# Joining stages of a fused transformer layer on one core: the prologue runs inside cross-attention, the feed-forward inside grouped attention's block, and the maxima contract one row more

### Which function is being tuned?

```python
# 1 cross-attention: 16 heads, latent width 32, 1601 context keys per batch
C_q = Q @ Wq_d; C_kv = K @ Wkv_d                      # (8,64,64), (8,1601,32)
scores = einsum('bnhl,bkl->bhnk', (C_q @ W_qk).reshape(b, n, 16, 32), C_kv) / sqrt(32)
x = x + einsum('bhnk,bkhd->bnhd', softmax(scores), (C_kv @ Wv_u).reshape(b, nkv, 16, 32))
# 2 grouped attention: 32 heads, 8 key/value heads of 128; 512 cached keys + 64 new ones of batch 0
x = x + softmax(q @ k_full / sqrt(128)) @ v_full @ wo.T
# 3 feed-forward, 1792 wide, each weight W = base + mean(|w - base|) * sign(w - base)
x = x + (silu(h @ W1.T) * (h @ W3.T)) @ W2.T
```

### What does the change do?

- The two prologue blocks are gone: their work runs in the block of cross-attention, in buffers laid over the sums of probabilities. Tile 0 of x is loaded, normed, turned and made into queries alone; the first context is loaded in four pieces; the keys of batch 0 are compressed next. Compression of batch 1 and the queries of tiles 1 to 3 are put between the first 16 maxima. The low parts of the queries of those tiles are formed on GpSimd from a copy that ScalarE makes.
- The sums of |w - base| move one batch later, so that the last batch has them too.
- The products of the maxima contract 97 rows; row 97 of the queries is zero until the shift is written.
- The last head of grouped attention, its outputs, the norm and the feed-forward are one block. Chunk 0 of the feed-forward weights is prepared in the last heads; each tile of x is normed when its output is added, and the first two chunks' gate products are taken in halves of 256 tokens. The norm's scaling moves from VectorE to ScalarE.

```diff
+    def over(self, name, shape, dt, old, skip=0):
+        return self.nc.alloc_sbuf_tensor_at(name, shape, dt, offset=self.address[old] + skip)
...
+    def tile_variance(self, dve, j):
+        dve.bn_stats(self.stats[:, j, :], self.core.x[:, j, :]).then_inc(self.s_stats, 1)
+        dve.wait_ge(self.s_stats, j + 1)
+        dve.bn_aggr(self.mean_var[:, j, :], self.stats[:, j, :]).then_inc(self.s_agg, 1)
+        dve.wait_ge(self.s_agg, j + 1)
+        dve.tensor_scalar(self.rstd[:, j:j + 1], self.mean_var[:, j, 1:2], EPS, None, ALU.add).then_inc(self.s_var, 1)
...
+    def tile_offset(self, dve, j):
+        dve.wait_ge(self.s_root, j + 1)
+        dve.reciprocal(self.rstd[:, j:j + 1], self.rstd[:, j:j + 1]).then_inc(self.s_rstd, 1)
+        dve.wait_ge(self.s_rstd, j + 1)
+        dve.tensor_scalar(self.offset[:, j:j + 1], self.mean_var[:, j, 0:1], self.rstd[:, j:j + 1], -1.0,
+                          ALU.mult, ALU.mult).then_inc(self.s_offset, 1)
+    def tile_scale(self, act, j):
+        act.wait_ge(self.s_offset, j + 1)
+        act.activation(self.normed[:, j, :], self.core.x[:, j, :], ACT.Identity, bias=self.offset[:, j:j + 1],
+                       scale=self.rstd[:, j:j + 1]).then_inc(self.s_norm, 1)
...
             def place_keys(b):
 
+                wait(sp, s_sb, HALVES * (b - 2))
                 sp.wait_ge(s_chi, b + 1)
+                place_part(sp, b, 0, c_high)
+                if b > 0:
+                    place_part(sp, b, 2 * LKV, c_high)
                 sp.wait_ge(s_clo, b + 1)
-                wait(sp, s_sb, HALVES * (b - 2))
-                for row, part in ((0, c_high), (LKV, c_low), (2 * LKV, c_high)):
-                    for g in range(GROUPS):
-                        sp.dma_start(c_t[row:row + LKV, b % 3, g * MAIN:(g + 1) * MAIN].bitcast(F32),
-                                     part[g * LKV:(g + 1) * LKV, 0:MAIN].bitcast(F32)).then_inc(s_ct, 16)
-                    sp.dma_start(c_t[row:row + LKV, b % 3, FULL * P:NCTX].bitcast(F32),
-                                 part[0:LKV, MAIN:C_WIDTH].bitcast(F32)).then_inc(s_ct, 16)
+                place_part(sp, b, LKV, c_low)
+            x = arg["x"].rearrange("b n e -> (b n) e")
+            def load_x(j):
+                sp.dma_start(core.x[:, j, :], x[j * P:(j + 1) * P, :]).then_inc(s_in[j], 16)
+            load_x(0)
+            sp.dma_start(wq_d[:, :, :], arg["Wq_d"].rearrange("(c p) q -> p c q", p=P)).then_inc(s_wq, 16)
+            qk = arg["W_qk"].rearrange("q (h l) -> q h l", h=XH)
+            for r in range(2):
+                sp.dma_start(w_qk[:, :, r, :], qk).then_inc(s_wq, 16)
+            sp.dma_start(w["wkv_d"][:, :, :], arg["Wkv_d"].rearrange("(c p) l -> p c l", p=P)).then_inc(s_wkv, 16)
+            load_first_context(core, ctx_t, sp, s_ctx0)
+            for j in range(1, TT):
+                load_x(j)
+            load_context(core, ctx_t, sp, 1, 1)
+            place_keys(0)
+            sp.wait_ge(s_zero, 2)
+            for base in (0, LKV):
+                sp.dma_start(wv_u[base:base + LKV, :, 0:XHD],
+                             arg["Wv_u"].rearrange("l (h d) -> l h d", h=XH)).then_inc(s_wv, 16)
+            sp.dma_start(index[:, :], arg["block_idx"].rearrange("(a k) -> a k", a=1)).then_inc(s_idx, 16)
+            sp.wait_ge(s_c, 1)
+            load_context(core, ctx_t, sp, 2, 0)
             for i in range(3):
                 load_pieces(0, i)
-            sp.dma_start(index[:, :], arg["block_idx"].rearrange("(a k) -> a k", a=1)).then_inc(s_idx, 16)
-            for b in range(BATCH):
+            place_keys(1)
+            sp.wait_ge(s_c, 2)
+            load_context(core, ctx_t, sp, 3, 1)
+            for b in range(2, BATCH):
...
+            pool.wait_ge(norm.s_norm, 1)
+            pool.memset(wv_u[:, :, :], 0.0).then_inc(s_zero, 1)
+            pool.wait_ge(s_zero, 2)
+            for n, base in enumerate((2 * LKV, 3 * LKV)):
+                pool.wait_ge(s_mask, 3 + n)
+                pool.memset(wv_u[base:base + 1, :, XHD:XHD + 1], 1.0).then_inc(s_mask, 1)
+            pool.wait_ge(s_mask, 5)
+            pool.memset(max_row[:, :, :], 0.0).then_inc(s_rest, 1)
+            pool.wait_ge(s_rest, 2)
+            pool.memset(c_t[0:SHIFT, :, NCTX:KT * P].bitcast(F32), 0.0).then_inc(s_rest, 1)
+            pool.wait_ge(s_rest, 3)
+            pool.memset(c_t[SHIFT:STACK, :, :].bitcast(F32), 1.0).then_inc(s_rest, 1)
+            pool.wait_ge(s_rest, 4)
+            pool.memset(q_t[SHIFT:STACK, :, :, :].bitcast(F32), 0.0).then_inc(s_rest, 1)
+            pool.wait_ge(s_rest, 5)
+            compressed_low(0)
+            compressed_low(1)
+            pool.wait_ge(s_clo, 2)
+            for j in range(1, TT):
+                pool.wait_ge(s_qhi, 2 * j + 2)
+                pool.wait_ge(s_qraw, j)
+                for odd in range(2):
+                    pool.tensor_tensor(query_rows(j, odd, 2 * LKV, SHIFT), query_copy(j, odd),
+                                       query_rows(j, odd, 0, LKV), ALU.subtract).then_inc(s_qlo[1], 1)
...
-                                   q_t[0:SHIFT, b, 2 * qt:2 * qt + 2, :].rearrange("p h n -> p (h n)"),
-                                   c_t[0:SHIFT, b % 3, at:at + PIECE_KEYS], start=True, stop=True)
+                                   q_t[0:STACK, b, 2 * qt:2 * qt + 2, :].rearrange("p h n -> p (h n)"),
+                                   c_t[0:STACK, b % 3, at:at + PIECE_KEYS], start=True, stop=True)
...
+            pe.wait_ge(s_mask, 1)
+            norm.tile_turn(pe, 0)
+            latent_queries(0)
+            queries(0)
+            pe.wait_ge(s_wkv, 16)
+            compress(0)
+            natural(0)
+            for j in range(1, TT):
+                norm.tile_turn(pe, j)
+            latent_queries(1)
             for i in range(MAXIMA):
                 max_scores(0, i)
+                if i == 1:
+                    compress(1)
+                if i == 3:
+                    natural(1)
+                if i in QUERIES_AT:
+                    queries(QUERIES_AT[i])
             turn_max(0)
+            pe.wait_ge(s_qhi, 2 * TT)
+            pe.wait_ge(s_qlo[1], 2 * (TT - 1))
+            pe.wait_ge(s_wv, 32)
...
+            norm.tile_root(act, 0)
+            norm.tile_exact(act, 0)
+            latent_copied(0)
+            queries_high(0)
             compressed(0)
             compressed_high(0)
+            act.wait_ge(s_chi, 1)
+            place_part(act, 0, 2 * LKV, c_high)
+            norm.rest_root(act)
+            for j in range(1, TT):
+                norm.tile_exact(act, j)
+            latent_copied(1)
+            act.wait_ge(s_rest, 1)
+            act.activation(warm[:, :], ones[:, 0:1], ACT.Exp)
             compressed(1)
             compressed_high(1)
-            for i in range(3):
-                abs_sum(0, i)
+            for j in range(1, TT):
+                queries_high(j)
+                queries_copied(j)
...
-                    if t == ABS_AT and b + 1 < BATCH:
-                        abs_sum(b + 1, 0)
+                    if t == ABS_AT:
+                        abs_sum(b, 0)
                     if t == 2 and b == 0:
                         compressed(2)
                         compressed_high(2)
-                if b + 1 < BATCH:
-                    abs_sum(b + 1, 1)
-                    abs_sum(b + 1, 2)
+                abs_sum(b, 1)
+                abs_sum(b, 2)
...
+            dve.wait_ge(s_in[0], 16)
+            norm.tile_variance(dve, 0)
+            norm.tile_normalise(dve, 0)
+            for odd in range(2):
+                dve.wait_ge(s_qhi, odd + 1)
+                dve.tensor_tensor(query_rows(0, odd, 2 * LKV, SHIFT), query_bank(0, odd, LKV),
+                                  query_rows(0, odd, 0, LKV), ALU.subtract).then_inc(s_qlo[0], 1)
+            rope_matrix()
+            for j in range(1, TT):
+                dve.wait_ge(s_in[j], 16)
+            norm.rest_variance(dve)
+            norm.rest_normalise(dve)
             place_values(0)
-            place_values(1)
             for i in range(MAXIMA):
                 take_max(0, i)
+                if i == 3:
+                    place_values(1)
...
+            for c in range(1, CH):
+                if c < SLOTS:
+                    sp.wait_ge(s["s"], TT * NH)
+                elif c == SLOTS:
+                    sp.wait_ge(s_wl, 3)
+                else:
+                    sp.wait_ge(s_quant, 3 * (c - SLOTS + 1))
+                load_ffn_weights(core, raw[c % SLOTS], s_raw[c % SLOTS], sp, c)
...
+            for qt in range(TT):
+                turn_last(qt)
+            pe.wait_ge(s["wol"], REP * NKV)
+            output_part(0, range(0, 2))
+            mix(NH - 1)
+            output_part(0, range(2, 3))
+            output_part(1, range(0, 3))
+            output_part(0, range(3, 4))
+            output_part(1, range(3, 4))
+            output_part(2, range(REP))
+            norm.tile_turn(pe, 0)
```

(134 more changed lines are left out.)

580 lines of the change are left out of this document (335 added, 245 removed).

### What does the profiler show before the change?

The page is one execution under the profiler, slowest core; times in us unless marked ns, Lnnn a source line. Parts: engine busy times, 40 slices in busy tenths (PEclk is TensorE's granted clock), DMA queues, the critical chain, the costliest instruction groups (busy, mean ns, idle before and its releaser), DMA issues. The chain is left out here.

```text
span 974.6 us, 15256 instructions
## 1 busy us (share of the span) xinstructions
PE 900.9 (92%) x5298; PEld 653.6 (67%) x5298; DVE 618.2 (63%) x994; ACT 508.8 (52%) x995; POOL 402.8 (41%) x264
## 2 busy tenths in 40 slices
PE   4868999999998879999999999999999997599997
PEld 2334455545453658888888888888888886488886
DVE  3453567656671538767577675757757575688883
ACT  2315666666665546636365463645636364355551
POOL 3025778777876024323234232333323231344430
PEclk9857999999999889999999999999999999799999
DMA  9374765642440721111010110101101000465521
GB/s 331 128 257 185 276 258 210 241 157 96 153 143 2 259 76 44 45 33 49 20 51 22 43 43 22 43 22 43 43 22 43 12 1 1 153 206 201 194 90 43
DMA packets 46178, 103.70 MB, mean 106 GB/s; under 512 B 11314, under 2 KB 16434, under 8 KB 45106
## 3 DMA queue, kind: packets, MB, share of 16 engines
q1 hardware_dynamic: 44754, 102.94, 30.8%
q10 hardware_dynamic: 1376, 0.13, 0.2%
HBM read 97.08 MB, written 1.05 MB: 101 GB/s over the span
## 5 line engine op out<-in xcount | busy, mean ns | idle before, releaser
L1336 POOL TENSOR_TENSOR head_probs<-head_probs,inverse_den 128x576 f32<-128x576 f32 x128 | 147.0, 1148 | 298.3 <-DVE inverse_den L1267 298.2
L813 DVE TENSOR_REDUCE max_part<-psum 128x1 f32<-128x804 f32 x128 | 120.9, 989 | 57.7 <-PE psum L618 57.7
L745 ACT ACTIVATE probs<-psum 128x512 f32<-128x512 f32 (+1 forms) x208 | 107.9, 601 | 51.8 <-PE psum L639 47.4
L1214 ACT ACTIVATE head_probs<-psum,neg_max 128x576 f32<-128x576 f32 x128 | 94.6, 739 | 76.6 <-PE psum L1105 43.0
L536 POOL TENSOR_TENSOR prob_sums<-probs 128x1024 f32<-128x1024 f32 x48 | 114.4, 2389 | 26.2 <-PE psum L669 14.0
L1280 DVE TENSOR_REDUCE neg_max<-psum 128x1 f32<-128x576 f32 x128 | 96.1, 754 | 36.2 <-PE psum L1089 28.2
L1260 DVE TENSOR_TENSOR probs_t_low<-psum,probs_t_high 128x512 fp32r<-128x512 f32 x128 | 87.5, 684 | 9.0 <-ACT probs_t_high L1220 7.9
L618 PE MATMUL psum<-c_t,q_t 96*128 96x402 f32 x256 | 80.2, 402 | 11.7 <-DMA c_t<-c_high 7.3
L1089 PE MATMUL psum<-k_high,query_t_high 128*128 (+1 forms) x256 | 84.1, 329 | 5.0 <-DVE query_t_low L1245 2.9
L618 PEld LDWEIGHTS psum<-c_t,q_t 96*128 96x128 f32 x256 | 47.0, 206 | 58.0 <-DVE max_part L813 30.7
L1104 PE MATMUL psum<-ident,head_probs 128*128 128x128 f32 x512 | 78.3, 275 | 5.7 <-DVE mixed_t_low L1305 3.9
(11 more groups left out here) (160 smaller groups left out, 1914.4 us busy)
## 6 DMA issues: line engine op xcount, KB each, us to landing
cache<-in_ctx_dram SPq DMA_DIRECT2D x4, 3202.0 KB, 11.5
ctx_t_odd<-in_ctx_dram SPq DMA_DIRECT2D x4, 3202.0 KB, 11.4
w_raw<-in_L_ffn_w_dram SPq DMA_DIRECT2D x24, 448.0 KB, 5.1
w_raw<-in_L_ffn_mean_w_dram SPq DMA_DIRECT2D x24, 448.0 KB, 6.1
ffn_raw<-in_L_ffn_w_dram SPq DMA_DIRECT2D x42, 256.0 KB, 3.8
ffn_raw<-in_L_ffn_mean_w_dram SPq DMA_DIRECT2D x42, 256.0 KB, 4.1
wq_nat<-in_L_attn_wq_dram SPq DMA_DIRECT2D x32, 256.0 KB, 2.7
wo_nat<-in_L_attn_wo_dram SPq DMA_DIRECT2D x32, 256.0 KB, 2.6
```

The lines of the kernel that those rows point to most:

```text
L745: act.activation(prob_buffer(b, t)[0:rows, half * BANK:(half + 1) * BANK], psum[0:rows, n % SCORE_BANKS, :], ACT.Exp, scale=XSCALE).then_i ...
L813: dve.tensor_reduce(max_part[:, qt, pair:pair + 1], psum[:, bank:bank + 2, 0:PIECE_KEYS], AX.XY, ALU.max).then_inc(s_max, 1)
L1214: act.activation(probs[:, qt, :].rearrange("p (a k) -> p a k", a=2), psum[:, 2 * (qt % 2):2 * (qt % 2) + 2, 0:HALF], ACT.Exp, bias=neg_max ...
L1336: pool.tensor_tensor(probs[:, qt, :], probs[:, qt, :], rden[:, qt:qt + 1].to_broadcast([P, KEYS]), ALU.mult).then_inc(s["norm"], 1)
```

### How fast was the old version?

| | before |
|---|---|
| median of 3 runs | 978.36 us |
| the profiled execution, its own time | 976.39 us |
| its span in the profile | 974.6 us |
| TensorE matmul busy | 900.9 us (92%) |
| TensorE weight load busy | 653.6 us (67%) |
| VectorE busy | 618.2 us (63%) |
| ScalarE busy | 508.8 us (52%) |
| GpSimd busy | 402.8 us (41%) |
| granted TensorE clock, mean | 0.964 |
| products of the maxima (L618), 96 rows, 402 columns | 256, 80.2 us, 402 ns each |
| memset of one row of c_t, 4992 elements (L258) | 4.3 us |

### What happened to the run time?

The kernel now needs 3.0% less time.

| | before | changed |
|---|---|---|
| median of 4 runs each | 977.18 us (974.94 to 979.28) | 947.88 us (944.95 to 949.82) |
| ratio, 95% interval | | 0.9698 [0.9662, 0.9734] |
| span of the profiled execution | 974.6 us | 946.9 us |
| granted TensorE clock, mean | 0.964 | 0.971 |

What follows compares the result with a forecast made beforehand. The prediction took TensorE to bound the kernel, with holes at the two places where stages are joined. Front 14, end 17 and maxima rows 4 us sum to 35 us, so 943 us, range 924 to 961 us.

Steps and rivals of the forecast that it cites:

- 14 us for the front: Start of the kernel up to the first maxima and scores: net gain of 14 us from an earlier start, less work given back.
- 4 us for the row added to the maxima: Maxima over 97 rows: 4 us allowed for fewer hindered weight loads, columns and passes unchanged; an estimate no row carries.
- 17 us for the end: Last head through feed-forward: net gain of 17 us as nearly all idle time and the low clock's cost go.
- 10.7 us of idle TensorE: From 830 to 860 us: 10.7 us idle, 9.1 us of it waits for the norm and first low weights; nearly all goes.
- 4 us for the lower clock: Second window between 830 and 860 us: runs at clock 0.66, worth about 4 us more.
- Having chunk 0 ready: End: with norm by tile and gate products in halves, chunk 0 ready should remove nearly all idle time and clock loss there.
- the preparation of chunk 1: End: may delay the last mixed head; in the strongest contrary case it stalls the outputs, giving 983 us (slower: 0.04).
- 25 us for an earlier start of the first maxima: Front: maxima start 25 us earlier than near 55 us, the first context needing only tile 0 and small weights ahead.
- 8 us for work now put between them: Maxima phase: queries of three tiles and compression of batch 1 stretch it by about 8 us at half clock.
- 3 us for the sums of the last batch: Last batch of cross-attention, where ScalarE sets the pace: the sums moved there cost about 3 us.
- The estimate for the keys: Front: first context landed by 16 us, compressed by 20, stacked behind the second context in the queue near 30.
- GpSimd's low parts: Front: may hold the first scores; with GpSimd's memsets, part of the strongest contrary case, 983 us (slower: 0.04).

### Why the time came out in the forecast's range, and which of its terms were too large

**The main cause.** The kernel went from 977.18 to 947.88 us because TensorE waits less at the two joints between stages. Of the 27.7 us between the profiled spans (974.6 and 946.9 us), 21.4 us are idle time of TensorE that is gone; the rest is less busy time, at a mean granted clock of 0.971 instead of 0.964. 17.7 us were won in the last heads of grouped attention and behind them, and 10.0 us ahead of it, where the first scores come 11.9 us earlier. With the changed end alone and the front as before, the kernel took 957.45 us against 974.66 on the same chip, a ratio of 0.9835 [0.98, 0.987], and its time from grouped attention's last full output product (the start of the last run of 48 output products ahead of the last head, 767.7 us before and 757.7 us in the changed kernel) to the end was 189.2 us, as in the changed kernel; before it is 206.9 us. The forecast was 943 us, in a range of 924 to 961 us: 14 us for the front, 4 us for the row added to the maxima and 17 us for the end, 35 us in all. The medians differ by 29.3 us; the profiles show 10, 0 and 17.7.

**The end, forecast 17 us: 17.7.** The forecast counted 10.7 us of idle TensorE between 830 and 860 us, 4 us for the lower clock, and a few more around the last head's mix. Of the idle time 2.3 us is left. From the start of the last output product to the first gate product it is 15.2 us before (835.4 to 850.5) and 2.0 us now (823.7 to 825.6), 13.2 us less; the last output product starts 1.7 us earlier behind the last full one (67.7 against 65.9 us), although two tiles are now turned among the outputs, 0.9 us each; the feed-forward from its first gate product takes 121.3 us instead of 124.1. The clock has 1.7 us in the first eight gate products, which took 3.5 us at 1.2 GHz before instead of 1.9, and 2 us in the turning of the normed tiles: 16 turns took 3.7 us at a granted clock of 0.50, and four now take 0.4 us of TensorE's time, so that 16 would take 1.7 us, an estimate from these rows. Together that is near the 4 us of the forecast. Before:

```profile
841.86 3.68 PE L157 MATMUL psum<-ident,norm_normed 128*128 128x128 f32 x16 [4.15 <-DVE norm_normed L146]
```

The parts are uneven. With the first two chunks' gate products taken over all 512 tokens, after the norm of the last tile, and nothing else changed, the kernel took 955.12 us, and the time from the last full output product to the end grew by 6.1 to 7.4 us (196.6 against 189.2 to 190.5 us in five executions with the halves), 2.6 us of it by the clock. Scaling the first two chunks of weights only after the last tile's norm as well gave 956.40 us and added 1.6 us. What is left to the kernel before, 8.7 us, belongs to the norm by tile, the missing barrier, the last head's order and the product for the mean of |w - base|, which before stood between the outputs and the norm (1.6 us of waiting, 0.35 us of work); these were not taken apart. Having chunk 0 ready, which the forecast named first, shows as a small part. But it was tried only without the halves, and single executions of one end block differ by 1.3 us. With the halves, TensorE takes the first gate product at 825.6 us; with the weights scaled late it came at 832.7 us. How much late weights would cost with the halves in place was not tried. The forecast feared that the preparation of chunk 1 delays the last mixed head; without it the last output product came 0.5 to 1.5 us earlier.

**The clock here.** With the gate products taken whole, the granted clock is 1.00 until TensorE has idled from 825 to 829 us and again from 830 us, 0.54 from 830 to 831 us, and 0.50 until about 837 us, although TensorE works without a gap from 831.4 us; with the halves it stays at 1.00. The Trainium skill, TensorE: Matmul & The Clock Gate, section "What's actually happening", says that "the default state is throttled, and activity releases the throttle". By that rule filled gaps are worth more than their length, and the trace agrees here: waits of 3.8 and 1.4 us, where the halves leave one of 1.6 us, and 2.6 us of clock on top.

**The front, forecast 14 us: 10.** The forecast took 25 us for an earlier start of the first maxima, less 8 us for work now put between them and 3 us for the sums of the last batch. The term that missed most is the first: the first maxima were to start 25 us earlier, near 30 us, when the keys are stacked; they started 21.1 us earlier, at 34.1 us. The estimate for the keys was right (the last stacking DMA is issued at 26.4 us and lands 3.4 us later); what it left out is TensorE itself. TensorE stood idle 5.3 us for the norm of tiles 1 to 3, because VectorE built the rotary matrix first (2.7 us) and ScalarE issued five DMAs, 4.3 us, ahead of the square root. The variance was ready at 22.2 us and the issues ended at 24.2 us, so it was they that held the root last. The clock fell to 0.50 in that wait, and the latent queries of these tiles took 5.4 us. With the norm moved ahead of both, the first maxima started at 30.4 us, the span was 942.7 us, 4.2 us less, and the median 944.59 us, 4.0 us below a kernel that differs from the changed one only by the row of the maxima, on the same chip.

**What the front gives back, forecast 8 us: 9.1.** From the first maxima to the first scores it is 22.2 us before and 31.3 us now. Compression of batch 1 and the queries of three tiles are in there, and the stage runs at 1.2 GHz from about 45 us on although TensorE is busy 17.5 of 21 us in the window from 50 to 71 us. One set of queries takes 2.05 us at the full clock and 3.78 at half. Then 1.3 us come back that the forecast missed, all of it by the end of the next compression. 0.5 us of it lies in the first scores, where before the load of the exponential's table (1.28 us on ScalarE) stood between the shift row and the first exponential; it is now behind the latent queries. 0.8 us is the clock, which returns earlier in that compression. TensorE's timelines, before and then changed:

```profile
82.15 4.68 PE L580 MATMUL psum<-cache,wkv_d 128*32 128x384 f32 x32
```

```profile
69.75 3.84 PE L637 MATMUL psum<-cache,wkv_d 128*32 128x384 f32 x32
```

GpSimd's low parts, which the forecast feared might hold the first scores, ended at 64.6 us and the scores started at 65.4, released by the shift row: they held nothing, with 0.8 us to spare.

**The sums in the last batch, forecast 3 us: 1.0.** In the last batch of cross-attention the lead over the kernel before falls from 13.2 to 10.9 us. With the last eighth of the sums left out, the one wait that they cause went, 1.0 us. The other 1.2 us is two groups of products near 284 us that ran at 1.2 GHz in the changed kernel, and without these sums too, but not before. The last 0.9 us of the front's lead went between there and the last full output product. 0.7 us of it lies ahead of the first head's scores, where the product for the mean of |w - base| and its coefficient now stand: the scores start 2.1 us after the end of the query products instead of 1.4. The forecast had no term for this move. TensorE's timelines, before and then changed:

```profile
356.51 0.40 PE L1089 MATMUL psum<-k_high,query_t_high 128*128 128x288 f32 x1 [1.41 <-DVE query_t_low L1245]
```

```profile
344.13 0.42 PE L1440 MATMUL psum<-abs_total,ones 128*128 128x3 f32 x2
346.41 0.40 PE L1311 MATMUL psum<-k_high,query_t_high 128*128 128x288 f32 x1 [1.86 <-DVE coeff L1714]
```

**The row added to the maxima, forecast 4 us: nothing.** The forecast allowed 4 us for weight loads that would be held up less with 97 rows. This step had no row of the profile behind it, and it was wrong: no run shows the term. With 96 rows again the span was 947.0 us against 946.9, a weight load 188 ns either way, and a product 349 against 348 ns. The Trainium skill, TensorE: Matmul & The Clock Gate, section "Step-by-step: what each phase is for", says of the weight load that "row count K doesn't matter here"; the durations agree.

### What carries over to other kernels?

When stages are joined, ask of each engine's queue what stands ahead of the one small operation that the next stage waits for: here five DMA issues and a rotary matrix ahead of a square root of 0.2 us cost 4 us of the span. Work that is cut so that its first half needs only the tiles that are ready fills a wait at almost no price (at the full clock, 24 products of 256 columns took 2.88 us, 12 of 512 take 2.72) and keeps the clock up as well. What a step is worth depends on the steps beside it: taken out behind another step, early preparation of the weights showed 1.6 us, hardly more than the 1.3 us by which single executions of one end block differ. Take such steps out in both orders before one of them is called small.

### What did the runs show of the hardware?

- The same instructions lost the full clock in different places. The products of the first queries in grouped attention ran at 1.2 GHz in the changed kernel, and at 2.4 in the kernel whose maxima contract 96 rows again, whose first head's scores came at 344.0 us instead of 346.4; both reached the last full output product within 0.6 us of each other. A difference of 2 us between two points of single traces is therefore weak evidence by itself. The kernel with the front as before reached this product 3.0 us earlier than before did.
- A DMA issue takes its engine's time: 4.3 us for five on ScalarE's queue, here ahead of the square root.
- VectorE's step that scales a chunk was held while GpSimd worked. Three such steps take 2.07 us alone; in the kernel whose first two chunks of weights were scaled late, three took 5.31 us from 841.90 us, while GpSimd's difference ran for 3.89 us from 842.11 us. Timelines of GpSimd and VectorE:

```profile
842.11 3.89 POOL L1776 TENSOR_TENSOR ffn_quant<-ffn_raw 128x1536 f32<-128x1536 f32 x1 [12.02 <-DMA ffn_raw<-in_L_ffn_mean_w_dram]
```

```profile
841.90 5.31 DVE L1686 SCALAR_TENSOR_TENSOR ffn_quant<-ffn_quant,coeff,ffn_raw 128x512 f32<-128x512 f32 x3
```

  The Trainium skill, GPSIMD Engine Reference, section 1, Specifications, calls GpSimd's SBUF interfaces shared with VectorE, with contention for VectorE instructions with two SBUF inputs, which these are; the trace agrees.
- The same is seen ahead of the norm in the changed kernel. VectorE's first two steps of the rotary matrix took 1.92 and 1.78 us and ended when GpSimd had cleared one row of the queries, an operation of 6.92 us that ended at 19.05 us. With the matrix built after the norm, each of the two took 0.28 us. The root behind them was held longer by the DMA issues, so this wait alone cost nothing here. Timelines of GpSimd and VectorE, changed kernel:

```profile
12.13 6.92 POOL L596 MEMSET q_t<- 1x8192 f32 x1
```

```profile
17.42 1.78 DVE L997 TENSOR_SCALAR swap<-swap,sin_col 128x128 f32<-128x128 f32 x1
```

- Gate products of the feed-forward come every 0.93 us for four before and every 0.91 us now. Their operands lie in other buffers; which of that does it was not tried.
